# GpSimd's value-bias sum ahead of a block move, and another order behind the last round

### Which function is being tuned?

```python
x = x + softmax(q(ln(x)) @ k(ctx).T * 512**-0.5) @ v(ctx)      # Wq, Wk, Wv with biases
x = x + (causal_softmax(rope(q_lat) @ wqk @ rope(k_lat).T * 32**-0.5) @ v_lat) @ l2o @ c_proj
h = bitlinear(ln(x), W1, b1)          # (16, 64, 2048)
h = gelu(h)
x = x + bitlinear(h, W2, b2)

def bitlinear(x, W, b):
    w_scale = clip(mean(abs(W)), 1e-5)
    Wq = clip(round(W / w_scale), -1, 1) * w_scale
    x_scale = clip(max(abs(x), axis=-1), 1e-5)
    xq = clip(round(x * (127 / x_scale)), -128, 127) * (x_scale / 127)
    return einsum("bnd,hd->bnh", xq, Wq) + b
```

### Which lines change?

- GpSimd in round 1: the move of W2's block (tern_moved) goes behind the sum with the value bias and the next root.
- Sync queue: wv is loaded behind the first pair's value tiles, no longer among them. The last output is stored in two column halves.
- Feed-forward input (norm_x2, quant_x2): x2 less its mean is written and its greatest magnitude read before the reciprocal root is there; the root then goes into the scales.
- Behind the loop: the turn of x1 (into bank 3) ahead of the product of pair 5, which is cut into three parts set between other work; the values' product behind the scores; other waits, banks and counts of keep_warm; VectorE takes one of ScalarE's two scalings of pair 6's hidden rows; the last product in column halves in two banks.

```diff
--- before.py
+++ after.py
...
             sp.wait_ge(sem("unit"), KC)
             sp.dma_start(cp_t, cp_in).then_inc(sem("cp_in"), 16)
             load_vals(0, 0, VSLOTS)
-            sp.dma_start(wv_t[:, :, :], wv_in).then_inc(sem("wv_in"), 16)
             load_x(1)
             load_vals(0, VSLOTS, NT)
+            sp.dma_start(wv_t[:, :, :], wv_in).then_inc(sem("wv_in"), 16)
             load_keys(1, 0)
             load_keys(1, 1)
             for n, (part, stage) in enumerate(((3, 3), (2, 2), (0, 0), (1, 1))):
...
                     for n in range(4):
                         part = rows_dram[:, at + n * w // 4:at + (n + 1) * w // 4].to_broadcast([P, w // 4])
                         sp.dma_start(b1_row[:, n * w // 4:(n + 1) * w // 4], part).then_inc(sem("b1_in"), 16)
-            for j in range(NP - LAG, NP):
+            for j in range(NP - LAG, NP - 1):
                 sp.wait_ge(sem("res"), j + 1)
                 sp.dma_start(out_pairs[j], x2s[j % NX][:, :]).then_inc(sem(f"stored{j % NX}"), 16)
+            j = NP - 1
+            for h in range(2):
+                r = slice(h * D // 2, (h + 1) * D // 2)
+                sp.wait_ge(sem("res"), j + 1 + h)
+                sp.dma_start(out_pairs[j][:, r], x2s[j % NX][:, r]).then_inc(sem(f"stored{j % NX}"), 16)
             for n in range(NX):
-                sp.wait_ge(sem(f"stored{n}"), 16 * len(range(n, NP, NX)))
+                sp.wait_ge(sem(f"stored{n}"), 16 * (len(range(n, NP, NX)) + (n == j % NX)))
 
         @block.gpsimd
         def _(pool):
...
                 if j == 0:
                     pool.wait_ge(sem("b2_in"), 16)
                 pool.wait_ge(sem("x2n"), j + 1)
-                pool.wait_ge(sem("fh_out"), 4 * j + 1)
+                if j == NP - 2:
+                    pool.wait_ge(sem("rope_k"), NP)
+                elif j == NP - 1:
+                    pool.wait_ge(sem("xq"), NP)
+                else:
+                    pool.wait_ge(sem("fh_out"), 4 * j + 1)
                 nc.gpsimd.tensor_tensor(x2s[j % NX][:, :], x2s[j % NX][:, :], b2_row[:, :], ALU.add).then_inc(sem("x2b"), 1)
 
             rsqrt(1, 1)
...
             for i in range(1, NP + 1):
                 k, j = stages_of(i)
                 rsqrt(2, k + 1)
-                if i == 1:
-                    pool.wait_ge(sem("tern"), 5)
-                    to = w2_raw[:, :].bitcast(F8)[:, 3 * F:4 * F].bitcast(F32)
-                    nc.gpsimd.tensor_copy(to, x2s[1][:, :]).then_inc(sem("tern_moved"), 1)
                 if j is not None:
                     rsqrt(3, j + 1)
                     add_b2(j)
...
                     add_bv(i)
                 if i + 1 < NP:
                     rsqrt(1, i + 2)
+                if i == 1:
+                    pool.wait_ge(sem("tern"), 5)
+                    to = w2_raw[:, :].bitcast(F8)[:, 3 * F:4 * F].bitcast(F32)
+                    nc.gpsimd.tensor_copy(to, x2s[1][:, :]).then_inc(sem("tern_moved"), 1)
             rsqrt(3, NP)
             add_b2(NP - 1)
 
...
                     mm = nc.tensor.transpose(to[:, k * P:(k + 1) * P], f.hq[:, at:at + P], ident_b[:, :])
                 mm.then_inc(sem("f_hqt"), 1)
 
-            def f_out_last(j, bank):
-                f = Ffn(j)
-                for k in range(F // P):
+            def f_out_part(j, bank, first, end):
+                f = Ffn(j)
+                for k in range(first, end):
                     if k % 8 == 0:
                         pe.wait_ge(sem(f"hqt{k // 8}_out"), j + 1)
                     mm = nc.tensor.matmul(bank, f.hq_t[:, k, :], w2_t[:, k, :], start=(k == 0), stop=(k == F // P - 1))
-                mm.then_inc(sem("f_o"), 1)
+                if end == F // P:
+                    mm.then_inc(sem("f_o"), 1)
+
+            def f_out_columns(j):
+                f = Ffn(j)
+                for part in range(2):
+                    pe.wait_ge(sem(f"hqt{part}_out"), j + 1)
+                    for h in range(2):
+                        r = slice(h * D // 2, (h + 1) * D // 2)
+                        for k in range(8 * part, 8 * part + 8):
+                            mm = nc.tensor.matmul(banks[1 + 2 * h][:, r], f.hq_t[:, k, :], w2_t[:, k, r],
+                                                  start=(k == 0), stop=(k == F // P - 1))
+                        if part == 1:
+                            mm.then_inc(sem("f_o"), 1)
 
             def f_out(j, bank):
                 f = Ffn(j)
...
                 pe.wait_ge(sem("hqt1_out"), j + 1)
                 product(bank, lambda k: f.hq_t[:, k, :], lambda k: w2_t[:, k, :], F // P).then_inc(sem("f_o"), 1)
 
-            def a_turn_x(k):
+            def a_turn_x(k, bank):
                 pe.wait_ge(sem("x1n"), k + 1)
-                transposes(banks[7], lambda m: x1n[:, m * P:(m + 1) * P], KC).then_inc(sem("a_xt"), 1)
+                transposes(bank, lambda m: x1n[:, m * P:(m + 1) * P], KC).then_inc(sem("a_xt"), 1)
 
             def a_latent(k, r, bank):
                 pe.wait_ge(sem("xt_out"), k + 1)
...
                         pe.wait_ge(sem("x2"), k)
                     else:
                         wait_unit(pe, BOUT)
-                    a_turn_x(k)
+                    a_turn_x(k, banks[7])
                 if i > 0:
                     score(i, 1)
                 if j is not None:
...
                     a_out(k, banks[7])
 
             k, ja, jb = NP - 1, NP - 2, NP - 1
+            jo = NP - 3
             pe.wait_ge(sem("pt_dve"), 2 * NP)
-            f_out(NP - 3, banks[4])
-            pe.wait_ge(sem("x2"), k)
-            a_turn_x(k)
-            keep_warm(3, banks[3][:, 0:P])
+            a_turn_x(k, banks[3])
+            f_out_part(jo, banks[4], 0, 3)
             pe.wait_ge(sem("apt1_out"), k)
             a_latent(k, 0, banks[6])
+            pe.wait_ge(sem("x2"), k)
+            a_latent(k, 1, banks[7])
             pe.wait_ge(sem("ya_out"), k)
             f_turn(ja, banks[2])
-            a_latent(k, 1, banks[7])
             pe.wait_ge(sem("yn"), NP)
             a_turn(k, "a_qt", q_lat, banks[0])
-            a_values(k, banks[5])
+            f_out_part(jo, banks[4], 3, 12)
             pe.wait_ge(sem("q_out"), k + 1)
...
             a_query(k, banks[0])
-            f_hidden(ja, 0)
+            f_out_part(jo, banks[4], 12, F // P)
             pe.wait_ge(sem("x1"), NP)
             pe.wait_ge(sem("k_out"), k + 1)
             a_scores(k, 0)
+            a_values(k, banks[5])
+            f_hidden(ja, 0)
             f_hidden(ja, 1)
...
             pe.wait_ge(sem("as_out"), k + 1)
-            keep_warm(6, banks[0][:, 0:P])
+            keep_warm(2, banks[0][:, 0:P])
             a_probs(k, 0, banks[7])
...
             keep_warm(2, banks[0][:, 0:P])
-            pe.wait_ge(sem("v_out"), k + 1)
             pe.wait_ge(sem("xqt_out"), ja + 1)
...
             a_out(k, banks[1])
-            pe.wait_ge(sem("apt1_out"), k + 1)
-            keep_warm(8, banks[6][:, 0:P])
-            pe.wait_ge(sem("fh_out"), 4 * ja + 4)
+            pe.wait_ge(sem("apt0_out"), k + 1)
+            keep_warm(8, banks[7][:, 0:P])
+            pe.wait_ge(sem("fh_out"), 4 * ja + 2)
             f_turn_hidden(ja, 0, banks[3])
-            f_turn_hidden(ja, 1, banks[4])
-            keep_warm(8, banks[6][:, 0:P])
+            keep_warm(8, banks[7][:, 0:P])
             pe.wait_ge(sem("ya_out"), k + 1)
             f_turn(jb, banks[2])
             pe.wait_ge(sem("hqt0_out"), ja + 1)
-            pe.wait_ge(sem("hqt1_out"), ja + 1)
+            pe.wait_ge(sem("fh_out"), 4 * ja + 4)
             for n in range(4):
                 f_hidden(jb, n)
-            pe.wait_ge(sem("v_out"), k + 1)
-            f_out(ja, banks[0])
-            keep_warm(4, banks[6][:, 0:P])
-            pe.wait_ge(sem("apt0_out"), k + 1)
+            pe.wait_ge(sem("apt1_out"), k + 1)
+            f_turn_hidden(ja, 1, banks[6])
+            f_out_part(ja, banks[0], 0, F // P)
             f_turn_hidden(jb, 0, banks[7])
+            pe.wait_ge(sem("hqt1_out"), ja + 1)
             f_turn_hidden(jb, 1, banks[6])
             pe.wait_ge(sem("x2"), k + 1)
-            f_out_last(jb, banks[1])
+            pe.wait_ge(sem("fh_out"), 4 * jb + 2)
+            f_out_columns(jb)
 
         @block.scalar
         def _(act):
...
                 act.wait_ge(sem("f_hqt"), 2 * j + n + 1)
                 copy(Ffn(j).hq_t[:, 8 * n:8 * n + 8, :].rearrange("p k q -> p (k q)"), bank.bitcast(BF16)).then_inc(sem(f"hqt{n}_out"), 1)
 
-            def xt_out(k):
+            def xt_out(k, bank):
                 act.wait_ge(sem("a_xt"), k + 1)
-                copy(flat(x1n_t), banks[7]).then_inc(sem("xt_out"), 1)
+                copy(flat(x1n_t), bank).then_inc(sem("xt_out"), 1)
 
             def qt_out(k, bank):
                 act.wait_ge(sem("a_qt"), k + 1)
...
                         for part in range(2):
                             abs_part(1, which, part, stage, 2)
                 if k is not None:
```

(95 more changed lines are left out.)

### Where does the old version spend its time?

The page is one execution under the profiler, slowest core; times in us unless marked ns, Lnnn a source line. Parts: engine busy times, 40 slices in busy tenths (PEclk is TensorE's granted clock), DMA queues, the critical chain, the costliest instruction groups (busy, mean ns, idle before and its releaser), DMA issues.

```text
span 578.0 us, 8754 instructions
## 1 busy us (share of the span) xinstructions
PE 540.8 (94%) x3476; PEld 277.3 (48%) x3476; DVE 349.9 (61%) x710; ACT 174.4 (30%) x430; POOL 42.1 (7%) x49
## 2 busy tenths in 40 slices
PE   6999899928999999999999999999999999899886
PEld 2775254504545364536444644554453545255653
DVE  5248843892677447942795268726774478356874
ACT  0142133231125313441145113431154034411541
POOL 0000100020110002000210011001100110010010
PEclk9999989977999999999999999999999999999898
DMA  8999999379456846675656745783578360600000
GB/s 305 421 413 410 357 418 327 144 284 392 147 197 245 296 162 245 229 246 229 228 196 234 292 144 188 257 328 100 188 260 312 122 225 1 238 1 18 3 2 36
DMA packets 30473, 127.70 MB, mean 221 GB/s; under 512 B 3928, under 2 KB 4312, under 8 KB 28768
## 3 DMA queue, kind: packets, MB, share of 16 engines
q1 hardware_dynamic: 28992, 125.91, 58.9%
q10 hardware_dynamic: 1440, 1.22, 0.6%
HBM read 125.02 MB, written 2.10 MB: 220 GB/s over the span
## 4 chain that ended last, share of the span: by engine, by line
PE 71%; DMA 11%; DVE 10%; issue 5%; ACT 1%; POOL 1%; SPq 0%; DVEq 0%; POOLq 0%
PE psum L342 28%; PE psum L373 11%; DMA val_ring<-in_vals 10%; PE psum L386 10%; PE psum L337 5%; PE psum L467 4%; DVE small L1014 3%; PE psum L543 3%; PE psum L519 2%; PE psum L393 2%; DVE f_arena L979 2%; DVE f_arena L980 2%; PE psum L503 2%; PE psum L478 1%; PE psum L488 1%
## 5 line engine op out<-in xcount | busy, mean ns | idle before, releaser
L386 PE MATMUL psum<-val_ring,p_t 128*64 128x512 f32 (+1 forms) x416 | 101.4, 621 | 19.5 <-DMA val_ring<-in_vals 19.3
L373 PE MATMUL psum<-key_ring,qk_t 128*64 128x400 f32 (+1 forms) x512 | 92.6, 505 | 0.0
L386 PEld LDWEIGHTS psum<-val_ring,p_t 128*64 128x64 f32 (+1 forms) x416 | 26.8, 139 | 83.7 <-issue 42.1
L373 PEld LDWEIGHTS psum<-key_ring,qk_t 128*64 128x64 f32 x512 | 34.1, 136 | 50.3 <-issue 48.8
L342 PE MATMUL psum<-wlat_t,x1n_t 128*128 128x512 f32 x128 | 57.9, 597 | 0.1
L342 PE MATMUL psum<-w_raw,f_arena 128*128 128x512 fp8e4 x240 | 54.3, 379 | 0.6 <-DVE f_arena L1000 0.6
L295 POOL TENSOR_TENSOR small<-small 128x1 f32<-128x1 f32 x24 | 19.1, 796 | 395.8 <-DVE small L940 395.8
L811 ACT ACTIVATE arena_a<-arena_a,small 128x64 f32<-128x64 f32 x112 | 37.2, 333 | 35.3 <-DVE small L1079 35.3
L342 PEld LDWEIGHTS psum<-w_raw,f_arena 128*128 128x128 bf16 x240 | 22.9, 98 | 34.2 <-issue 9.4
L342 PEld LDWEIGHTS psum<-wlat_t,x1n_t 128*128 128x128 f32 x128 | 23.6, 190 | 25.2 <-issue 24.3
L753 ACT ACTIVATE x1n_t<-psum 128x512 f32<-128x512 f32 x15 | 9.0, 597 | 79.6 <-PE psum L337 79.6
(11 more groups left out here) (186 smaller groups left out, 726.4 us busy)
## 6 DMA issues: line engine op xcount, KB each, us to landing
val_ring<-in_vals SPq DMA_DIRECT2D x96, 512.0 KB
key_ring<-in_keys SPq DMA_DIRECT2D x48, 800.0 KB, 6.8
key_ring<-in_keys SPq DMA_DIRECT2D x16, 802.0 KB, 6.3
f_arena<-in_w SPq DMA_DIRECT2D x4, 1024.0 KB, 16.1
val_ring<-in_vals SPq DMA_DIRECT2D x8, 260.0 KB
f_arena<-in_fold SPq DMA_DIRECT2D x4, 512.0 KB, 5.4
x_in<-in_x SPq DMA_DIRECT2D x8, 256.0 KB, 2.7
w_raw<-in_w SPq DMA_DIRECT2D x2, 1024.0 KB, 19.8
```

The source lines that it names most:

```text
L373: mm = nc.tensor.matmul(bank[b * T:(b + 1) * T, 0:KEYS[c]], qk_t[:, 2 * h + kk, b * T:(b + 1) * T], key_unit(c, h)[:, kk, b, :], start=(h ...
L386: mm = nc.tensor.matmul(banks[0][b * T:(b + 1) * T, :], p_t[0:r, t, b * T:(b + 1) * T], val_ring[0:r, n % VSLOTS, b, :], start=(t == 0), s ...
```

### How fast was the old version?

| | before |
|---|---|
| time, median of 3 (us) | 573.98 (571.93 to 577.08) |
| profiled execution: its time / its span (us) | 579.83 / 578.0 |
| TensorE matmul busy | 540.8 us, 94% |
| VectorE, ScalarE, GpSimd busy | 349.9, 174.4, 42.1 us |
| DMA moved | 127.70 MB, 221 GB/s over the span |
| DMA in the first 60 us | 388 GB/s |
| DMA from 110 to 115 us | 0 GB/s |
| longest wait of the sync queue for xb, 60 to 250 us | 21.3 us |
| mean granted clock of TensorE, share of full speed | 0.976 |

### What was expected?

TensorE, busy 94% of the span, was taken as the bound, with gains where it idles or work is late. 9 + 2 + 3 = 14 us, 574 - 14 = 560 us, 8 times in 10 between 553 and 567.

### Did it help?

Run time went down by 2.9%.

| | before | after |
|---|---|---|
| time, median (us) | 574.36 (571.93 to 577.08) | 557.18 (555.3 to 562.07) |
| ratio to before | | 0.9711, 95% interval 0.9647 to 0.9776 |
| profiled execution's span (us) | 578.0 | 560.2 |
| TensorE matmul busy (us) | 540.8 | 533.7 |
| DMA, 110 to 115 us (GB/s) | 0 | 411 |

The kernel is 17.2 us faster. Beside a later set of runs of the kernel before (574.38 us) the changed kernel took 556.01 us, ratio 0.9683 (0.9650 to 0.9715). The profiled execution of the kernel before took 579.83 us, longer than every other execution of it; single timelines of it therefore need a check against other traces.

A forecast was written before the change was run, and what follows sets the result against it.

The forecast's parts named there:

- GpSimd's order: End of round 1: with GpSimd's sum ahead of W2's block, the attended values leave their bank earlier; 9 us.
- the load of Wv: Round 0: moving Wv's 1 MB behind the value tiles shortens a DMA wait of 11.63 us; 2.7 us, counted as 2.
- behind the loop: After the last round: earlier turn of x1 (2 us), x2's range read during the root (1), column halves (0.3); 3 us.
- some 13 us earlier: Round 1: how much sooner the sync queue goes on to keys and value tiles with GpSimd's sum first.
- VectorE as the new limit: End of round 1: VectorE's ternary work and softmax scaling, ending at 130.71 us, then set the time; step 9.9 us earlier.
- The 1 us that the forecast took off for late tiles: End of round 1: about 1 us taken off the 9.9 us because value tiles may still arrive late.
- The fear that Wv would come late: Round 0, part of the other side: Wv's late arrival holds up the projection; no size or chance of its own.
- The turn of x1: Behind the loop: last turn ahead of the 3.62 us product, 3 us earlier, 2 kept as VectorE gets more softmax work.
- The greatest magnitude of x2: Feed-forward input: x2's range read while GpSimd takes the root, taking its 1.17 us off the chain; counted as 1 us.
- Column halves: Last product: halves hide half an eviction, 0.3 us, which doubled weight loads may eat.
- The other side: Late loads only move the DMA wait, halves and split products cost more than they hide: 575 us; within 1% 0.05, slower 0.02.

### Why was the prediction right, and where its sizes were off?

Forecast was 560 us, from 9 us by GpSimd's order, 2 by the load of Wv and 3 behind the loop. The kernel took 557.2 us, 17.2 us less than before.

**GpSimd's order is the main cause.** The forecast said: the sync queue, which works its list in order, waits until GpSimd has added the value bias to x, and that sum stands behind the move of a W2 block that waits for VectorE; with the sum first, the queue goes on and TensorE no longer stands still for want of value tiles. That was right. With the sum put ahead of the move and nothing else changed, the kernel took 563.06 us against 573.43, 10.4 us by the medians and 9.1 us (6.8 to 11.3) by the ratio, against 9 forecast. In the profile before, the DMA engines moved 0 GB/s from 110 to 115 us and TensorE then stood still for 12.4 us; with the edit they moved 360 GB/s in those 5 us, and TensorE's longest wait for a value tile at the end of round 1 was 1.2 us. The Trainium skill, "DMA: Bandwidth & Descriptors", in "Anatomy of one DMA — SWDGE (gpsimd) path", says that DMA engines do not wait on semaphores, the issuing sequencer does, before it dispatches; the trace agrees: from 110 to 115 us, in the queue's wait of 21.3 us, the engines were busy 0.00 of the time.

The forecast's "some 13 us earlier" for the queue was not what happened: the next keys were asked for at 99.10 us and not 119.13, 20.0 us earlier, and the value tiles behind them at 110.94 and not 121.27, 10.3 us earlier. The tiles were then held by the slots of their ring and no longer by GpSimd, and they no longer arrived behind 3.2 MB of keys that had been asked for just ahead of them. The 9 us did not rest on the 13; they were read from VectorE's timeline.

**VectorE as the new limit** was right: with the sum moved alone, round 1's attended values left their bank right behind VectorE's softmax scaling, at 126.95 us, without idle time. The forecast put the end of that scaling at 130.7 us. Of the 3.7 us between, 2.9 are the clock of one execution: TensorE's granted clock was 0.66 from 70 to 80 us in the one that was profiled before, and all of round 1 was late by that much. A kernel that still had GpSimd's old order, with the same work up to there at a clock of 1.00, ended the scaling at 127.8 us and evicted the attended values at 137.61 us, 3.0 us ahead of the profile before. Held against this trace the edit brought the eviction 10.7 us earlier, which fits the 10.4 us of the medians: 9.8 us in which VectorE had waited for TensorE, and 0.8 us by which its own work ended earlier. The 1 us that the forecast took off for late tiles was not lost, as TensorE's last product with values ended 1.2 us ahead of the eviction.

Part of the 0.8 us is that VectorE's durations were forecast from a stretch in which GpSimd worked beside it: two ternary operations took 1.72 and 3.23 us there, 1.29 and 2.35 us once GpSimd was idle, 1.3 us less. The sum did not stop costing VectorE, though: where it now stands a scaling of 128x512 took 1.41 us beside it instead of 0.55. The Trainium skill, "SBUF — State Buffer", in "Who interferes with whom", says that a VectorE instruction with two SBUF inputs, or in a 2-port mode, and a GpSimd one that reads SBUF block each other on a shared port. The durations agree with it: GpSimd's sum took 2.24 us beside the two ternary operations, and 1.26 us at its new place, where VectorE's instruction was the one that grew.

**The load of Wv** was forecast at 2 us. Put behind round 0's value tiles alone it gave 1.3 us (interval 0 to 2.8), and put back into the changed kernel it cost 2.7 us by the medians, with intervals that overlap a little. The traces of that second pair agree: round 1's attended values came 2.3 us later and round 7's 2.4. The size is right as far as this resolves it. The fear that Wv would come late did not come true: TensorE's wait ahead of round 0's projection was 0.69 us in the profiles before and after, and it was ScalarE's copy of the input that ended it, not a DMA.

**Behind the loop** is the term that was mis-sized: forecast 3 us; the pieces that repeat in every trace give 6.2. The new order there, with GpSimd's list and the load of Wv as before, gave 5.0 us by the medians and 3.8 us (1.6 to 6.0) by the ratio. Where the difference from 6.2 goes is not shown. "Old order" stands below for the kernel before, the one with GpSimd's sum moved alone and the one with Wv's load moved alone; "new order" for the changed kernel and the one with only what lies behind the loop changed. Three steps:

- The turn of x1 ahead of a 3.62 us product: forecast 3 us, cut to 2 because VectorE gets more work in the softmax. The turn itself did come 3.1 us earlier, 10.3 us behind the last attended values and not 13.4. From the last attended values to the scores it was 28.6 us with the old order and 24.4 with the new, 4.2 us. In the profile before, the timeline of TensorE shows no pause in the last 25 us ahead of the scores, so it is work taken from ahead of them that this needed, and the product the forecast named is still ahead of them, in three pieces. The values' product (3.67 us) and 1.03 us of the hidden product went behind the scores, and 0.83 us of products on nothing fell away; this the forecast left out. No run tells these apart. The cut for VectorE was wrong: from the scores to the sum of the last x2 it was 17.0 to 17.3 us with the old order and 17.1 with the new, nothing was given back.
- The greatest magnitude of x2 read while GpSimd takes the root: forecast 1 us, measured 1.4 (6.3 to 4.9 us from the sum to the turn of the quantized input). The root's 1.17 us alone were no gap on VectorE, which rounded pair 6's hidden rows meanwhile (1.29 us); in the new order that rounding stands elsewhere, one half ahead of the sum and one behind the last input.
- Column halves: forecast 0.3 us, measured 0.6, from the start of the last product to the end: 6.35 us in the changed kernel, 6.96 with the last product, its eviction and its store in one piece. From the last eviction's end to the end of the span it was 2.18 us and not 2.49, so the store too became shorter. Doubled weight loads cost nothing that shows: the product took 3.65 us in halves and 3.61 in one piece.

**The other side** that the forecast named, late loads that only move the wait, did show in part: value tiles still made TensorE wait 0.2 to 1.2 us at a time, but mostly while VectorE was busy anyway.

The two first profiles show 7.7 us behind the loop and not 6.2. The rest is TensorE's clock: the last product took 5.28 us in the profile before and 3.61 us in another execution of the same code. The forecast gain of 14 us was 3 us short of the 17.2 measured, and that is about what it was short behind the loop.

### What carries over to other kernels?

Where a queue issues its loads in a fixed order, look for the slowest producer behind any semaphore in that list, and ask what else stands in that producer's own list: here a small move on an engine that is 7% busy cost 10 us. What it is worth is then read from the next engine to become the limit, with durations from a stretch in which its neighbours are as idle as they will be; and look at what the moved work runs beside in its new place. Compare stretches between landmarks over several traces before a difference of two is called the change's: rows that agree within 0.1 us or so in every trace of one order are structure; one that differs between executions of the same code is not the change's.

### What did the runs show of the hardware?

- VectorE's and GpSimd's operations lengthened each other where they overlapped: two of VectorE's took 1.72 against 1.29 us and 3.23 against 2.35 us, GpSimd's sum 2.24 against 1.26 us. Where the same sum ran beside a shorter operation of VectorE, only that one grew, from 0.55 to 1.41 us. The profile shows it as busy time, not as a wait.
- TensorE's granted clock fell from 1.00 to 0.50, that is from 2.4 to 1.2 GHz, at other places in executions of the same code: with the old last product it took 5.28, 5.30 and 3.61 us. The granted clock was 0.50 from 570 to 572 us in the first and from 556 to 558 us in the second, and 1.00 in the third. TensorE's last two waits ahead of the product were the same in all three, 1.37 and 0.68 us.
